# Two feed-forward passes with learned unit functions: hidden units from two stacked copies of the features, and one layer's weights loaded earlier

### Which function is being tuned?

```python
def ffn(x):                                     # M = 64 features, 16 hidden units each
    s = einsum('btd,dm->btm', x, Win) + bin_    # 256 -> 64
    h = relu(s[..., None] * W1 + b1)            # W1, b1: [64, 16]
    g = einsum('btmh,mh->btm', h, W2) + b2
    return einsum('btm,md->btd', g, Wout) + bout
...
x = x + 0.5 * ffn(layernorm(x))                 # the first pass
x = x + memory(layernorm(x))                    # a scan over time
x = x + 0.5 * ffn(layernorm(x))                 # the second pass
x = x + 0.5 * local_transformer(layernorm(x))   # two layers of local attention and gated MLP
x = x + attention(x)
x = x + 0.5 * local_transformer(layernorm(x))
```

### Which lines change?

The spread is gone. The two copies of the features in PSUM feed ScalarE directly: a ReLU of 128 partitions holds one hidden unit of each feature in the upper half and another in the lower half, so eight ReLUs cover all sixteen units. The first three are multiplied by diagonal matrices of W2 on TensorE and summed in PSUM; VectorE adds the other five, each times its column of W2, in a chain that begins with that PSUM tile. Wout is loaded twice, one copy under the other, so that the output matmul adds the two halves. Both output biases are folded into one row, cut into a high and a low part, which a matmul of ones adds. The feature bias is folded into the ReLU's bias. In the scan of the memory stage SyncE now loads the first local attention's weights, eight pieces of 128x512; ScalarE makes the high part and GpSimd the low part. The second pass no longer does it.

```diff
+    NF, HID = 64, 8
+    ON_PE = 3
...
+        self.cols = sb("cols", [P, 2 + 3 * HID])
+        self.bias = sb("bias", [P, HID])
+        self.diagonal = sb("diagonal", [P, self.ON_PE, P])
+        self.out_bias = sb("out_bias", [NF, 2, D], F32R)
+        self.ones = sb("ones", [NF, P], F32R)
+        self.b2_rows = sb_early("b2_rows", [NF, P])
+        self.bout = sb_early("bout", [NF, D])
+        self.bias_row = sb_early("bias_row", [NF, D])
+        self.bias_high = sb_early("bias_high", [NF, D], F32R)
...
-                       (self.cols[:, :], w["cols"]), (self.sel_f[:, :, :], w["sel"]),
-                       (self.w2_mask[:, :, :], w["w2_mask"]), (self.wout[:, :], w["wout"]))
+                       (self.cols[:, :], w["cols"]), (self.wout[0:NF, :], w["wout"]), (self.wout[NF:P, :], w["wout"]),
+                       (self.bout[:, :], w["bout"].to_broadcast([NF, D])))
...
-        ps_t, ps_s, ps_b, ps_g, ps_o = ps("kan_pt", KD), ps("kan_ps", 1), ps("kan_pb", 2), ps("kan_pg", 1), ps("kan_po", 2)
+        ps_t, ps_s, ps_g, ps_o = ps("kan_pt", KD), ps("kan_ps", 2), ps("kan_pg", 2), ps("kan_po", 2)
...
-        load = W.attention(S, 0, NG) if W else NoLoad()
...
+                def prepare(n, p):
+                    if not first_use(n):
+                        return
+                    dve.wait_ge(loaded, 16 * kan.LOADS)
+                    nc.vector.scalar_tensor_tensor(kan.bias[:, :], w1c, b_in, b1c, ALU.mult, ALU.add).then_inc(col_ready, 1)
+                    dve.wait_ge(cleared, 3)
+                    nc.vector.tensor_scalar(kan.b2_rows[:, :], kan.b2_rows[:, :], cols[0:NF, 1:2], None,
+                                            ALU.mult).then_inc(rows_ready, 1)
+                    dve.wait_ge(arrived[NG], 16)
+                    for i in range(ON_PE):
+                        nc.vector.tensor_scalar(kan.diagonal[:, i, :], ident[:, :], w2c[:, i:i + 1], None,
+                                                ALU.mult).then_inc(diagonal_ready, 1)
+                def out_bias(n, p):
+                    if not first_use(n):
+                        return
+                    dve.wait_ge(bias_summed, 1)
+                    nc.vector.tensor_tensor(kan.bias_row[:, :], ps_o[0:NF, 1, 0:D], kan.bout[:, :], ALU.add).then_inc(bias_made, 1)
+                    dve.wait_ge(bias_high, 3)
+                    for i in range(2):
+                        nc.vector.tensor_tensor(kan.out_bias[32:33, i, :], kan.bias_row[32:33, :], kan.bias_high[32:33, :],
+                                                ALU.subtract).then_inc(bias_ready, 1)
                 def normalise(n, p):
@@ -255,26 +268,16 @@
                     ln_apply(nc, dve, ln, stats, x, z, n, p, z_ready)
-                def split(n, p):
...
-                def g_out(n, p):
...
+                def weigh(n, p):
                     wait_reuse(dve, out_done, n, 2, 2)
-                    nc.vector.tensor_scalar(g[:, p, :], ps_g[:, 0, :], g_bias, None, ALU.add).then_inc(g_ready, 1)
+                    for i in range(STEPS):
+                        dve.wait_ge(relu_done, n * HID + ON_PE + i + 1)
+                        if i == 0:
+                            dve.wait_ge(g_begun, n + 1)
+                        else:
+                            dve.wait_ge(g_step, n * STEPS + i)
+                        nc.vector.scalar_tensor_tensor(g[:, p, :], h[:, ON_PE + i, :], w2c[:, ON_PE + i:ON_PE + i + 1],
+                                                       g[:, p, :] if i else ps_g[:, p, :], ALU.mult, ALU.add).then_inc(g_step, 1)
...
-                pipeline(NG, 2, [(5, g_out), (3, split), (1, normalise), (0, statistics), (5, residual)] +
-                         ([(6, enter_stats)] if enter else []) +
-                         [(1, lambda n, p: load.low(dve, n)), (1, build_w2)])(dve)
+                pipeline(NG, 2, [(0, statistics), (0, prepare), (1, normalise), (2, out_bias), (3, weigh), (4, residual)] +
+                         ([(5, enter_stats)] if enter else []))(dve)
...
-                def s_out(n, p):
...
                 def relus(first, last):
                     def stage(n, p):
-                        for j in range(first, last):
-                            act.wait_ge(spread_done, n * MT + j + 1)
-                            if after_first(n):
-                                act.wait_ge(g_halves, (n - 1) * 2 + j // 4 + 1)
-                            nc.scalar.activation(h[:, j, :], ps_b[:, j % 2, :], ACT.Relu, bias=b1c[:, j:j + 1],
-                                                 scale=w1c[:, j:j + 1]).then_inc(relu_done, 1)
+                        if first_use(n):
+                            act.wait_ge(col_ready, 1)
+                        act.wait_ge(s_done, n + 1)
+                        for i in range(first, last):
+                            if i < ON_PE:
+                                wait_reuse(act, g_begun, n, 1)
+                            else:
+                                if after_first(n):
+                                    act.wait_ge(g_step, (n - 1) * STEPS + i - ON_PE + 1)
+                            nc.scalar.activation(h[:, i, :], ps_s[:, p, :], ACT.Relu, bias=kan.bias[:, i:i + 1],
+                                                 scale=w1c[:, i:i + 1]).then_inc(relu_done, 1)
                     return stage
-                pipeline(NG, 2, [(4, relus(0, 2)), (3, s_out), (4, relus(2, 4)), (2, turned), (4, relus(4, 8)), (0, lambda n, p: load.high(act, n)), (2, cast_sel)] +
+                def cut_bias(n, p):
+                    if not first_use(n):
+                        return
+                    act.wait_ge(bias_made, 1)
+                    act.wait_ge(cleared, 3)
+                    for i in range(2):
+                        nc.scalar.activation(kan.out_bias[0:1, i, :], kan.bias_row[0:1, :], ACT.Identity).then_inc(bias_high, 1)
+                    nc.scalar.activation(kan.bias_high[32:33, :], kan.bias_row[32:33, :], ACT.Identity).then_inc(bias_high, 1)
+                pipeline(NG, 2, [(2, turned), (3, relus(0, HID)), (2, cut_bias)] +
...
+                def sum_bias(n, p):
+                    if not first_use(n):
+                        return
+                    pe.wait_ge(rows_ready, 1)
+                    nc.tensor.matmul(ps_o[:, 1, 0:D], kan.b2_rows[:, :], wout[0:NF, :], start=True, stop=True).then_inc(bias_summed, 1)
                 def project(n, p):
-                    weights_here(pe, n)
-                    wait_reuse(pe, s_ready, n, 1)
+                    if first_use(n):
+                        pe.wait_ge(loaded, 16 * kan.LOADS)
+                    wait_reuse(pe, relu_done, n, 2, HID)
                     pe.wait_ge(zT_ready, n * KD + KD)
                     for k in range(KD):
-                        last = nc.tensor.matmul(ps_s[:, 0, :], win[:, k, :], zT[:, p, k, :],
+                        last = nc.tensor.matmul(ps_s[:, p, :], win[:, k, :], zT[:, p, k, :],
                                                 start=(k == 0), stop=(k == KD - 1))
                     last.then_inc(s_done, 1)
-                def spread(*js):
...
-                def over_h(half):
...
+                def begin(n, p):
+                    if first_use(n):
+                        pe.wait_ge(diagonal_ready, ON_PE)
+                    if n >= 2:
+                        pe.wait_ge(g_step, (n - 2) * STEPS + 1)
+                    for i in range(ON_PE):
+                        pe.wait_ge(relu_done, n * HID + i + 1)
+                        last = nc.tensor.matmul(ps_g[:, p, :], kan.diagonal[:, i, :], h[:, i, :],
+                                                start=(i == 0), stop=(i == ON_PE - 1))
+                    last.then_inc(g_begun, 1)
                 def outwards(n, p):
-                    pe.wait_ge(g_ready, n + 1)
+                    if first_use(n):
+                        pe.wait_ge(bias_ready, 2)
+                        pe.wait_ge(bias_high, 3)
+                    pe.wait_ge(g_step, n * STEPS + STEPS)
                     for j in range(G):
                         if j % 2 == 0:
-                            wait_reuse(pe, x_done, n, 1, 2)
+                            if after_first(n):
+                                pe.wait_ge(x_done, (n - 1) * 2 + j // 2 + 1)
+                            nc.tensor.matmul(ps_o[:, j // 2, :], kan.ones[:, :], kan.out_bias[:, :, :].rearrange("p i d -> p (i d)"),
+                                             start=True, stop=False)
                         last = nc.tensor.matmul(ps_o[:, j // 2, (j % 2) * D:(j % 2 + 1) * D],
-                                                g[:, p, j * P:(j + 1) * P], wout[:, :], start=True, stop=True)
+                                                g[:, p, j * P:(j + 1) * P], wout[:, :], start=False, stop=(j % 2 == 1))
                         if j % 2 == 1:
                             last.then_inc(out_done, 1)
```

(107 more changed lines are left out.)

50 lines of the change are left out of this document (5 added, 45 removed).

### What did one profiled run look like?

The page is one execution under the profiler, slowest core; times in us unless marked ns, Lnnn a source line. Parts: engine busy times, 40 slices in busy tenths (PEclk is TensorE's granted clock), DMA queues, the critical chain, the costliest instruction groups (busy, mean ns, idle before and its releaser), DMA issues. The chain is left out here.

```text
span 1835.5 us, 35136 instructions; the slowest of 8 cores (1815.1 to 1835.5 us)
## 1 busy us (share of the span) xinstructions
PE 1531.9 (83%) x12716; PEld 1117.7 (61%) x12716; DVE 1262.7 (69%) x3207; ACT 1012.9 (55%) x2453; POOL 466.7 (25%) x638
## 2 busy tenths in 40 slices
PE   6698984969999699799996986799999976877767
PEld 2376773347888588577875885444444434666557
DVE  4574978448998566599985665288888815854764
ACT  4312421548888555388875542257777743852663
POOL 1262732034444100344440002100000014301410
PEclk9898986768999899899998997879999967988899
DMA  4000001011000100110000002422222102011000
GB/s 118 23 24 1 4 4 41 6 52 35 24 16 6 30 19 7 52 38 23 14 7 28 24 24 83 144 54 66 61 60 72 37 1 80 5 40 62 29 7 15
DMA packets 43052, 66.00 MB, mean 36 GB/s; under 512 B 8426, under 2 KB 26560, under 8 KB 41216
## 3 DMA queue, kind: packets, MB, share of 16 engines
q1 hardware_dynamic: 41472, 62.04, 11.5%
q0 software_dynamic: 288, 0.79, 0.2%
q10 hardware_dynamic: 1120, 0.93, 0.2%
HBM read 52.37 MB, written 8.52 MB: 33 GB/s over the span
## 5 line engine op out<-in xcount | busy, mean ns | idle before, releaser
L2228 DVE TENSOR_REDUCE ah_mpart<-ah_ps_m 128x1 f32<-128x1024 f32 x192 | 228.0, 1216 | 55.1 <-PE ah_ps_m L2268 54.7
L2189 ACT ACTIVATE ah_pm<-ah_ps_s 128x512 f32<-128x512 f32 x384 | 204.6, 597 | 65.5 <-PE ah_ps_s L2286 61.1
L2268 PE MATMUL ah_ps_m<-ah_k_st,ah_q_st 48*128 48x512 f32 x384 | 154.1, 480 | 27.2 <-DVE ah_mpart L2228 15.0
L1314 POOL TENSOR_TENSOR wa_turned<-wa_by_cos,wa_by_sin 128x1024 f32<-128x1024 f32 x43 | 102.2, 2377 | 285.1 <-DVE wa_by_sin L1429 285.1
L1365 ACT ACTIVATE wa_pr<-wa_pr,wa_nmx 128x256 f32<-128x256 f32 x336 | 167.0, 510 | 6.8 <-DVE wa_nmx L1477 5.5
L2286 PEld LDWEIGHTS ah_ps_s<-ah_q_st,ah_k_st 50*128 50x128 f32 x512 | 83.6, 193 | 98.7 <-ACT ah_pm L2189 78.3
L2286 PE MATMUL ah_ps_s<-ah_q_st,ah_k_st 50*128 50x512 f32 (+1 forms) x512 | 139.0, 383 | 5.0 <-issue 2.8
L1306 POOL TENSOR_TENSOR wa_rn<-wa_ssm,consts 128x16 f32<-128x16 f32 x43 | 126.6, 2945 | 3.6
L1383 ACT ACTIVATE wa_pT<-wa_ps_p 128x512 f32<-128x512 f32 x168 | 92.6, 598 | 61.5 <-PE wa_ps_p L1585 61.5
L1471 DVE CUSTOM_DVE_ANT_0 wa_pr<-wa_ps_s,wa_mask 128x256 f32<-128x256 f32 x336 | 121.7, 418 | 4.7 <-PE wa_ps_s L1636 4.6
L1585 PE MATMUL wa_ps_p<-identity,wa_pr 128*128 128x128 f32 x672 | 104.1, 291 | 22.6 <-ACT wa_pr L1374 17.3
(11 more groups left out here) (289 smaller groups left out, 4466.0 us busy)
## 6 DMA issues: line engine op xcount, KB each, us to landing
lw_stage<-in_l_w_dram SPq DMA_DIRECT2D x36, 256.0 KB, 3.7
ah_k_st<-k_parts SPq DMA_DIRECT2D x32, 256.0 KB
lw_stage<-in_l_wqkv_dram SPq DMA_DIRECT2D x24, 256.0 KB, 3.2
wa_table_in<-in_l_table_all_dram SPq DMA_DIRECT2D x32, 128.0 KB
k_parts<-ai_parts SPq DMA_DIRECT2D x16, 256.0 KB
ah_k_st<-k_parts SPq DMA_DIRECT2D x32, 128.0 KB
ah_q_st<-q_parts SPq DMA_DIRECT2D x32, 96.0 KB
late<-inner SPq DMA_DIRECT2D x42, 63.5 KB
```

Source lines behind the costliest of these rows:

```text
L1314: nc.gpsimd.tensor_tensor(turned[:, :, :], by_cos[:, :, :], by_sin[:, :, :], ALU.add).then_inc(sum_done, 1)
L2189: nc.scalar.activation(pm[:, i % RING * COLS:(i % RING + 1) * COLS], ps_s[i % 3][:, :], ACT.Exp, scale=DF ** -0.5).then_inc(p_ready, 1)
L2228: nc.vector.reduce_max(mpart[:, u, i // 2, i % 2:i % 2 + 1], ps_m[i % 2][:, :, :].rearrange("p a k -> p (a k)"), AX_X).then_inc(max_done, 1)
L2268: mm = nc.tensor.matmul(ps_m[i // 2 % 2][:, i % 2, :], q_st[MAX_ROWS, u, t * P:(t + 1) * P].bitcast(F32R), k_st[MAX_ROWS, u, ch * COLS:(ch ...
```

### How fast was the old version?

| what | us |
|---|---|
| time, median of 3 | 1830.69 (1830.65 to 1843.62) |
| time of the profiled execution | 1837.32 |
| its span, slowest core (core 0) | 1835.5 |
| spans of the eight cores | 1815.1 to 1835.5 |
| TensorE busy | 1531.9 (83%) |
| VectorE busy | 1262.7 (69%) |
| ScalarE busy | 1012.9 (55%) |
| GpSimd busy | 466.7 (25%) |
| first pass | 0 to 73.7 |
| second pass | 299 to 386.8 |

### Did it help?

Faster: a run takes 1.0% less time than it did.

The changed kernel took 1816.17 us (median of 4, 1814.68 to 1885.2) against 1837.15 us for the kernel before beside it (1830.65 to 1917.72). The ratio is 0.9896, 95% interval 0.987 to 0.9922. The uppermost times of both are disturbed executions, which the ratio leaves out. The slowest core's span fell from 1835.5 to 1814.5 us, the mean of the eight spans by 14.2 us, from 1823.6 to 1809.4 us.

The account below looks back on a forecast made before the run. TensorE's fixed order was taken to bound both passes. First pass -14 us, second -25 and scan +4 summed to -35 us, giving 1796 us, range 1780 to 1813 us.

Parts of the forecast that it names:

- 14 us less in the first pass: First pass: a group every 8.6 us instead of 11.2, and fill and tail about 6 us less, saving about 14 us.
- The pace of a group: Both passes: TensorE's fixed order bounds them, and a group should come every 8.6 us instead of 11.2 us.
- Fill and tail 6 us shorter: First pass, before and after the steady groups: the fill and tail lose about 6 us.
- The start of the first pass: Ahead of the first ReLU: a round trip goes away with the spread; no separate size given.
- The second pass, -25 us: Second pass: the first pass's gain at a lower clock, plus two cut pieces per group shed, about 25 us saved.
- The weight cutting's share: Second pass: two cut pieces per group leave ScalarE and VectorE, also ahead of the first ReLU; no separate size given.
- The scan, +4 us: Memory stage's scan: eight added GpSimd subtractions may show in the steps that load; 4 us charged.
- GpSimd's own 10 us: Scan: eight GpSimd subtractions of about 1.2 us each, GpSimd being busy 65.5 of 136 us there.
- The way to a slower kernel: Passes keep their length, scan stretches 10 us, giving 1840 us; no own chance, 0.13 within 1%, 0.02 slower.

Follow-up runs that it names:

- both waits taken out: Changed kernel with all normalisations before VectorE's first chain, preparation after the second normalisation, and bias row ahead of that chain; ratio to the kernel before 0.9819 (0.9735 to 0.9902).
- six executions that make the low parts in the scan: Changed kernel, four runs reordering its engines' programs, and the kernel before with only the loads moved; ratios to the kernel before 0.9819 to 0.998.

### Why was the prediction wrong, and where it was right?

The kernel became about 1% faster (0.9896, interval 0.987 to 0.9922), where 1796 us, about 2%, had been forecast: 14 us less in the first pass, 25 less in the second, 4 more in the scan. The main cause is that the first pass loses nearly all that it wins per group, and the second a part of it, to waits in the fill (the time in which the first groups go through the stages) that stand only in the order of the engines' programs. Two such waits cost 12.4 us of the first pass: with both taken out it fell from 71.2 to 58.8 us, and the mean span of the eight cores was 34.0 us under that of the kernel before, against 14.2 us for the change as it is. One of the two costs the second pass 7.4 us too.

The forecast's 14 us for the first pass were three intervals between groups, 2.6 us less each, and about 6 us less in fill and tail. By the output matmuls of core 0, on which the forecast read its interval:

| first pass of core 0, us | before | changed kernel | both waits taken out |
|---|---|---|---|
| start to the first group's output matmuls | 45.0 | 47.1 | 33.2 |
| first group's to the fourth's | 24.8 | 18.2 | 17.9 |
| fourth group's to the end of the pass | 4.0 | 6.8 | 5.6 |

- **The pace of a group: the saving about right, in part by luck.** Forecast was a group every 8.6 us in place of 11.2, 7.8 us in three intervals; measured were 6.5. But 11.2 us was only the first interval of the kernel before (the others were 9.7 and 3.9, 8.3 on the mean), and the changed kernel's were 7.3, 5.6 and 5.4, 6.1 on the mean: both figures were too long by much the same. Three diagonal matmuls took 2.74 us (forecast 2.9; 1.5 x 1.99 us, from which it was scaled, is 3.0), five sums on VectorE about 4.2 us from the first's start to the last's end (forecast 3.5), eight ReLUs 5.46 us (forecast 5.8).
- **Fill and tail 6 us shorter: wrong, and this is the step that failed.** They became 4.9 us longer (2.1 and 2.8), and 10.2 us shorter with the two waits taken out. The term was put down without following the engines' orders through the first four groups. The fourth group's normalisation stands behind the first group's chain of sums on VectorE; TensorE's fourth transposes wait for it, and the second group's diagonal matmuls stand behind those. From the first group's diagonal matmuls to the second's passed 13.3 us. With the chain put one step later in VectorE's order, and nothing else changed but what follows the chain, 6.5 us passed, and the passes shrank by 7.3 and 7.4 us. No run was aimed at the tail; what makes it longer is open.
- **The start of the first pass: the second wait, left out.** The forecast had the first ReLU come sooner, as the spread's round trip is gone. It came 2.4 us later (27.0 against 24.6 us), because VectorE's one-time preparation waits for the last weight load ahead of the first normalisation, at 15.56 us on core 0. With the preparation moved behind the second group's normalisation the first ReLU came at 20.9 us. That alone shortened the pass by only 2.5 us: the same edit had put the output's bias row behind VectorE's first chain of sums, where ScalarE waited 5.4 us for it ahead of its next copies, and from the first group's diagonal matmuls to the second's now passed 16.4 us. With the bias row made earlier, on top of the normalisation's order, the move was worth another 5.1 us (63.9 to 58.8).
- **The second pass, -25 us: too much by the same stall.** Measured were -18.3 us; without the stall, -25.7 (by the cores whose matmuls ran at the faster clock, -16.5 and -23.6). The weight cutting's share, about 11 us in the forecast (25 less 14), was 9.5 us with the loads moved alone.
- **The scan, +4 us: right in its sign, too small.** It measured +7.0 us. GpSimd's own 10 us were counted and a part of them charged; what showed was VectorE's chain of state updates, 31.0 us, and 36.7 us beside GpSimd's subtractions. With the subtractions left out the chain cost 31.0 us again and the scan fell from 92.5 to 87.5 us. With the loads moved alone, and the old passes kept, the scan became 9.5 us longer and the second pass 9.5 us shorter: the move of the loads by itself pays next to nothing (ratio 0.998, 0.9966 to 0.9993).
- **The way to a slower kernel** was to be half clock throughout, VectorE's chain in line with the matmuls, and a scan 10 us longer by a VectorE slowed beside GpSimd. The scan's part came, with 7 us. The clock's came in small: TensorE was at its lower level at the start of the pass (the first two groups' transposes took 1.97 us each, the third's 1.07), after the stall (1.94 us) and in the last group's output matmuls, and mostly at the higher level between.

In the six executions that make the low parts in the scan its mean varied between 91.7 and 95.0 us. That goes with the granted clock: cores at 0.90 or more took 90.5 to 92.6 us, cores at 0.86 or less 92.9 to 98.5. What moves the clock there is open.

### What carries over to other kernels?

With few groups (here four), follow the programs of all engines through the fill in order, before the cost of a group is worth counting: an instruction waits for all that stands ahead of it on its engine, needed or not. One-time preparation goes behind the first groups' work, not ahead of it, but no part of it that another engine waits for goes behind a long chain; and an early producer (normalisation) goes ahead of a long chain that waits on others. Work moved into another stage is priced by what it does to the engine that bounds that stage, not by the idle time of the engine that gets it.

### What did the runs show of the hardware?

- VectorE's small updates with two inputs in SBUF (128x32) took 283 ns on the mean, 328 ns in the scan where GpSimd made eight subtractions of about 1.29 us, and 283 ns again without them; another operation with two SBUF inputs went 438, 483, 448 ns. The cost falls on few of them: the median stayed at 252 ns, and five of 128 updates, each met by a subtraction, took 1.20 to 1.28 us, about as long as the subtraction itself. Operations that read PSUM did not move: the predicated copy 727 ns before and after, the product with the chunk sums 411 and 412 ns. The Trainium skill, SBUF — State Buffer, section "Who interferes with whom", says that a VectorE instruction with two SBUF inputs contends with a GpSimd instruction that reads SBUF; the traces agree with these numbers, and give the price for the chain of updates here as about 5.7 us for 10.3 us of subtractions.
- After 5.72 us of idleness in the changed kernel's first pass TensorE made the fourth transposes in 1.94 us and the projection behind them in 3.26 us, where the third transposes and the projection behind those took 1.07 and 1.88 us at the higher level; with 1.14 us of idleness they took 1.09 and 1.88 us. This stall cost its own length and 2.2 us more of slower matmuls (0.87 and 1.38 us).
